# Eight turns written out in place of a loop, in a gated cross-attention and graph-attention kernel

### What is the reference?

```python
# x, ctx: 32 sequences x 128 tokens x 256; all float32
x = x + tanh(g_xattn) * cross_attention(layernorm(x), ctx)   # 16 heads of 16, band mask of +-64
nodes = {-1: layernorm(x)}
for c in range(6):                                            # a chain of six attention nodes
    q = ew[c, 0] * (nodes[in_q] @ We[eq] + be[eq])
    k = ew[c, 1] * (nodes[in_k] @ We[ek] + be[ek])
    v = ew[c, 2] * (nodes[in_v] @ We[ev] + be[ev])
    nodes[c] = act_w[c] * mha(q, k, v, Wq[c], Wk[c], Wv[c], Wo[c]) + q   # 8 heads of 32
x = x + tanh(g_ffn) * layernorm(nodes[5])
```

### What does the change do?

The steps of all eight jobs are put in one list per engine, each step with its job; the loops go. Steps that run ahead are left out in the last turn. The semaphores for the steps ahead go, each wait is for a constant, and a wait for a count that the same engine has already waited for is left out (`need`). On the DMA queue a result is stored 12 TensorE steps behind its turning back instead of at the end of the turn, the context is fetched at the step that used the one before, and the reloads and fetches of a ninth job are left out. The arithmetic on each tile stays the same.

```diff
+def whole(order):
+    steps = [st for st in order if st in AHEAD]
+    for turn in range(ITERS):
+        steps += [st._replace(job=turn + (st in AHEAD)) for st in order if turn + (st in AHEAD) < ITERS]
+    return steps
+
+STEPS = {engine: whole(ORDER[engine]) for engine in ORDER}
...
-        of_body = {name: sem(name) for name in SIGNALS}
-        of_ahead = {name: sem(f"{name}_ahead") for name in AHEAD_SIGNALS}
-        def at(name, it, st, shift=0):
-            return sig(name, st), due(name, it, st, shift)
+        signal = {name: sem(name) for name in SIGNALS}
+        def at(name, st):
+            return signal[name], WHEN[name, st]
+
+        def once(engine):
+            met = {}
+            def need(what, count):
+                if count > met.get(what.name, 0):
+                    engine.wait_ge(what, count)
+                    met[what.name] = count
+            return need
...
-            with sp.Fori(0, ITERS - 1) as it:
-                for z in range(CHAINS):
-                    fetch_ctx(it, z, it + 1)
-                for st in ORDER["pe"]:
-                    if st.kind == "cross_out":
-                        fetch_x(it, st.z, it + 1)
-                    if st in last_use:
-                        reload(it, *last_use[st])
-                for z in range(CHAINS):
-                    store(it, z)
...
+            STORE_BEHIND = 12
+            finished = []
+            for n, st in enumerate(STEPS["pe"]):
+                if st.kind == "v" and st.stage == CROSS and st.job + 1 < ITERS:
+                    sp.wait_ge(*at("ctx_split", st._replace(kind="split")))
+                    load_ctx(st.job + 1, st.z)
+                if st.kind == "cross_out" and st.job + 1 < ITERS:
+                    sp.wait_ge(*at("dve_took", st))
+                    load_x(st.job + 1, st.z)
+                if weight_of(st) and LAST_USE[st.job, weight_of(st)] == st:
+                    reload(st.job, *weight_of(st))
+                if st.kind == "turn_back":
+                    finished.append((n, st))
+                if finished and n == finished[0][0] + STORE_BEHIND:
+                    st = finished.pop(0)[1]
+                    store(st.z, st.job)
...
-                    pe.wait_ge(*at("scaled", it, Step("scale", z, st.stage, st.part)))
-                    for had, shift in users_before(st, TURNS, lambda other: number(other) % TURN_BANKS, before_loop):
-                        pe.wait_ge(*at("pt_ready", it, had, shift))
+                    need(*at("scaled", Step("scale", z, st.stage, st.part, st.job)))
+                    if u >= TURN_BANKS:
+                        need(*at("pt_ready", of_unit("turn_p", u - TURN_BANKS)))
...
-            for st in FIRST["pe"]:
-                step(0, st, True)
...
-            with pe.Fori(0, ITERS) as it:
-                for st in ORDER["pe"]:
-                    step(it + 1 if st in AHEAD else it, st)
+            for st in STEPS["pe"]:
+                step(st)
```

More of the change, by code:

```diff
@@ L39 @@
 AQ, AK, AV, AO = range(4)
-Step = namedtuple("Step", "kind z stage part")
+Step = namedtuple("Step", "kind z stage part job")
 def wiring():
@@ L122, in spell @@
     kind, part = (name[:-1], int(name[-1])) if name[-1].isdigit() else (name, 0)
-    return Step(NAMES.get(kind, kind), int(place[0]), int(place[1]), part)
+    return Step(NAMES.get(kind, kind), int(place[0]), int(place[1]), part, 0)
 AHEAD_KINDS = ("split", "moments", "normalize", "turn", "keys", "q", "v")
@@ L159 @@
          "pt_ready": "dve", "mixed": "pe", "out_high": "act", "out_taken": "dve"}
[L161 to L174, removed]
@@ L177 @@
[L177 to L184, removed]
+WHEN = {(name, st): n + 1 for name, kinds in SIGNALS.items()
+        for n, st in enumerate(st for st in STEPS[MAKER[name]] if st.kind in kinds)}
@@ L187 @@
+PROJ = [st for st in STEPS["pe"] if st.kind in ("edge",) + SIGNALS["projected"] and st.kind not in ("node_out", "last_out")]
+BANK = {st: n % PROJ_BANKS for n, st in enumerate(PROJ)}
+SCORES = [st for st in STEPS["pe"] if st.kind == "scores"]
+UNITS = [st._replace(kind="unit", part=G * st.part + n) for st in SCORES for n in range(G)]
+NUMBER = {st: n for n, st in enumerate(UNITS)}
+MIXES = [st for st in STEPS["pe"] if st.kind == "mix"]
 PROBS = 3
 def number(st):
-    return UNITS.index((st.z, st.stage, st.part))
@@ L195, in last_scores @@
[L195 to L213, removed]
@@ L216, in of_unit, with before, last_scores, last_unit @@
-def of_unit(kind, u):
[L217 to L223, removed]
+    return NUMBER[st._replace(kind="unit")]
+def of_unit(kind, u):
+    return UNITS[u]._replace(kind=kind)
+def before(st, users):
+    n = users.index(st)
+    return users[n - 1] if n else None
+def last_scores(z, s, job):
+    return [st for st in SCORES if (st.z, st.stage, st.job) == (z, s, job)][-1]
+def last_unit(kind, z, s, job):
+    return [st for st in UNITS if (st.z, st.stage, st.job) == (z, s, job)][-1]._replace(kind=kind)
@@ L226, in units_of, with out_step @@
 def units_of(s):
     return 2 * G if s == CROSS else G
[L231 to L242, removed]
+def out_step(z, s, job):
+    return Step("last_out" if s == STAGES else "node_out", z, s, 0, job)
@@ L245, in bank_of, with weight_of @@
+def weight_of(st):
+    if st.stage == CROSS:
+        return None
+    if st.kind in ("qh", "k", "v"):
+        return st.stage - 1, ("qh", "k", "v").index(st.kind)
+    if st.kind in ("edge", "node_out", "last_out"):
+        return st.stage - 2, WQ if st.kind == "edge" else WO
+    return None
+LAST_USE = {}
+for st in STEPS["pe"]:
+    if weight_of(st):
+        LAST_USE[st.job, weight_of(st)] = st
 def bank_of(st):
-    if st.kind in ("node_out", "last_out"):
-        st = Step("edge", st.z, st.stage, 0)
@@ L249, in bank_of @@
-    return PROJ.index(st) % PROJ_BANKS
-assert len(PROJ) % PROJ_BANKS == 0
+    return BANK[st._replace(kind="edge") if st.kind in ("node_out", "last_out") else st]
 def build(nc, a):
@@ L411, in rows_place @@
         def rows_place(st):
-            return CHAINS * (st in AHEAD) + st.z
+            return CHAINS * (st.job % 2) + st.z
         def on_all(dram, n):
@@ L420, in _, with load_x, load_ctx @@
         def _(sp):
[L421 to L425, removed]
+            def load_x(job, z):
+                sp.dma_start(x_in[z][:], x_v[job, z]).then_inc(x_loaded[z], 16)
+            def load_ctx(job, z):
+                sp.dma_start(ctx_t[z][:], ctx_v[job, z]).then_inc(ctx_loaded[z], 16)
             def stage(n):
@@ L481, in store @@
[L481 to L493, removed]
@@ L509, in _, with reload @@
-            for st in ORDER["pe"]:
[L510 to L515, removed]
+            def reload(job, c, w):
+                n, job_n = (c + 2, job) if c + 2 < NODES else (c + 2 - NODES, job + 1)
+                if job_n == ITERS:
+                    return
+                sp.wait_ge(*at("edged" if w == WQ else "projected", LAST_USE[job, (c, w)]))
+                place = w_in[n % 2][:, w] if w < IN else w_out[n % 2][:, w - IN]
+                kept = a["w_in"][n, :, w] if w < IN else a["w_out"][n, :, w - IN]
+                sp.dma_start(place.bitcast(F32), kept).then_inc(w_loaded[w][n % 2], 16)
@@ new lines, in store @@
+            def store(z, job):
+                sp.wait_ge(result_ready[z], job + 1)
+                sp.dma_start(out_v[job, z], result[z][:]).then_inc(stored[z], 16)
+            STORE_BEHIND = 12
[14 more added lines that the diff above has]
+                    store(st.z, st.job)
@@ L516, in _ @@
+            for n, st in finished:
+                store(st.z, st.job)
+            for z in range(CHAINS):
                 sp.wait_ge(stored[z], 16 * ITERS)
-                sp.wait_ge(x_loaded[z], 16 * (ITERS + 1))
-                sp.wait_ge(ctx_loaded[z], 16 * (ITERS + 1))
         @block.gpsimd
         def _(pool):
+            need = once(pool)
             for z in range(CHAINS):
@@ L544, in step @@
                 elif st.kind == "normalize" and st.stage == 1:
-                    pool.wait_ge(*at("normed", it, st))
+                    need(*at("normed", st))
                     nc.gpsimd.tensor_tensor(x1[z][:], x1[z][:],
@@ L558, in step @@
                     u = number(st)
-                    pool.wait_ge(*at("inv_ready", it, st))
+                    need(*at("inv_ready", st))
                     p = probs[:, u % PROBS]
                     nc.gpsimd.tensor_tensor(p, p, bcast(inv_sum[:, u % 4, :], G, SEQ),
[L562 to L567, removed]
-                    step(it + 1 if st in AHEAD else it, st)
+                                            ALU.mult).then_inc(signal["scaled"], 1)
+            for st in STEPS["pool"]:
+                step(st)
         @block.scalar
         def _(act):
+            need = once(act)
             act.wait_ge(scalars_in, 3 * 16)
@@ L587, in _, with take @@
                                      scale=scale_of(n)).then_inc(prep_high, 1)
-            def take(it, st, bias, out):
```

(154 more changed lines are left out.)

125 lines of the change are left out of this document (52 added, 73 removed).

### Where does the old version spend its time?

One profiled execution on the slowest core, in us unless ns is written; L12 is line 12 of the kernel. 1 busy time (PEld: TensorE's weight loads), 2 busy tenths in 40 slices (PEclk: granted clock), 3 DMA queues, 4 the chain that ended last, 5 costly groups with the idle time before them and its releaser, 6 DMA issues.

```text
span 1732.0 us, 50385 instructions
## 1 busy us (share of the span) xinstructions
PE 1530.9 (88%) x17624; PEld 1378.7 (80%) x17624; DVE 1145.6 (66%) x2634; ACT 1104.6 (64%) x5026; POOL 678.9 (39%) x661
## 2 busy tenths in 40 slices
PE   6567999889997999879997999979997899979997
PEld 5456898778986898768986898868986789858986
DVE  2346676676676766766676766766667766766666
ACT  2326677567765677657675767756766676756775
POOL 0023334433445334533445334442445334443344
PEclk8878999999998999999999999999999999999999
DMA  7930343114231233213331233213331133213400
GB/s 264 335 130 8 93 136 119 56 44 130 88 98 58 93 111 100 80 46 112 96 124 58 69 110 111 81 45 99 123 123 58 56 112 119 74 51 93 135 26 14
DMA packets 58628, 167.75 MB, mean 97 GB/s; under 512 B 6768, under 2 KB 16112, under 8 KB 58352
## 3 DMA queue, kind: packets, MB, share of 16 engines
q1 hardware_dynamic: 58352, 164.16, 29.5%
HBM read 144.22 MB, written 19.92 MB: 95 GB/s over the span
## 4 chain that ended last, share of the span: by engine, by line
PE 59%; issue 18%; POOL 8%; ACT 8%; DVE 4%; DMA 2%; SPq 0%; POOLq 0%; ACTq 0%; DVEq 0%
PE ps_proj L812 18%; PE ps_turn L966 9%; PE ps_proj L818 8%; POOL probs L561 6%; PE ps_score L956 6%; PE ps_proj L827 5%; PE ps_out L982 5%; ACT probs L633 5%; PE ps_proj L832 3%; PE ps_proj L849 2%; DMA probs_t<-wq_dram 1%; ACT node_t L593 1%; ACT qh_t L593 1%; DVE probs_t L791 1%; PE ps_score L845 1%
## 5 line engine op out<-in xcount | busy, mean ns | idle before, releaser
L633 ACT ACTIVATE probs<-ps_score,neg_max 128x128 f32<-128x128 f32 x2080 | 734.8, 398 | 283.2 <-DVE neg_max L783 281.8
L561 POOL TENSOR_TENSOR probs<-probs,inv_sum 128x512 f32<-128x512 f32 x520 | 540.2, 1042 | 919.0 <-DVE inv_sum L788 918.7
L633 ACT ACTIVATION_READ_ACCUMULATOR probs<-ps_score,neg_max 128x1 f32 x2080 | 495.1, 238 | 0.0
L791 DVE COPY probs_t<-ps_turn 128x512 f32<-128x512 f32 x520 | 355.1, 683 | 175.9 <-PE ps_turn L966 175.2
L783 DVE TENSOR_REDUCE neg_max<-ps_score 128x4 f32<-128x512 f32 x520 | 342.6, 680 | 134.1 <-PE ps_score L956 134.1
L966 PE MATMUL ps_turn<-ident,probs 128*128 128x128 f32 x2080 | 329.1, 281 | 74.0 <-DVE probs_t L791 38.3
L966 PEld LDWEIGHTS ps_turn<-ident,probs 128*128 128x128 f32 x2080 | 233.0, 142 | 116.6 <-POOL probs L561 92.7
L812 PE MATMUL ps_proj<-node_t,w_in 128*128 128x256 f32 x1536 | 228.8, 291 | 13.9 <-ACT node_t L593 11.8
L812 PEld LDWEIGHTS ps_proj<-node_t,w_in 128*128 128x128 f32 x1536 | 195.5, 189 | 27.9 <-ACT node_t L593 22.8
L956 PEld LDWEIGHTS ps_score<-k_t,qh_t 32*128 32x128 f32 x4160 | 134.9, 195 | 42.6 <-issue 27.4
L956 PE MATMUL ps_score<-k_t,qh_t 32*128 32x128 f32 x4160 | 160.0, 293 | 7.7 <-ACT qh_t L593 7.7
(11 more groups left out here) (100 smaller groups left out, 1946.2 us busy)
## 6 DMA issues: line engine op xcount, KB each, us to landing
w_in<-w_in_dram SPq DMA_DIRECT2D x138, 512.0 KB, 3.9
w_out<-w_out_dram SPq DMA_DIRECT2D x92, 512.0 KB, 4.2
w_in_dram<-node_t SPq DMA_DIRECT2D x12, 512.0 KB, 4.2
probs_t<-we_t_dram SPq DMA_DIRECT2D x18, 256.0 KB, 4.6
x_in<-x_dram SPq DMA_DIRECT2D x18, 256.0 KB, 2.7
ctx_t<-ctx_t_dram SPq DMA_DIRECT2D x18, 256.0 KB, 3.0
out_dram<-result SPq DMA_DIRECT2D x16, 256.0 KB, 3.2
w_in_dram<-w_in SPq DMA_DIRECT2D x6, 512.0 KB, 5.1
```

The source lines that it names most:

```text
L561: nc.gpsimd.tensor_tensor(p, p, bcast(inv_sum[:, u % 4, :], G, SEQ), ALU.mult).then_inc(sig("scaled", st), 1)
L633: last = nc.scalar.activation(probs[:, u % PROBS, i, :], ps_score[j][:, i * SEQ:(i + 1) * SEQ], ACT.Exp, bias=neg_max[:, u % 4, i:i + 1], ...
L791: nc.vector.tensor_copy(probs_t[z][:, st.part].rearrange("p i q -> p (i q)"), ps_turn[number(st) % TURN_BANKS][:]).then_inc(sig("pt_ready" ...
```

### How long did it take before?

| | |
|---|---|
| median of 3 runs | 1739.22 us |
| the profiled execution's own time | 1733.87 us |
| its span | 1732.0 us |
| busy: TensorE matmul, weight load | 1530.9 us (88%), 1378.7 us (80%) |
| busy: VectorE, ScalarE, GpSimd | 1145.6 (66%), 1104.6 (64%), 678.9 us (39%) |
| TensorE matmul busy in each 200 us from 170 to 1570 us | 181.0 to 182.3 us |
| mean granted clock of TensorE | 0.97 in 170 to 370 us, 0.98 later |
| DMA | 167.75 MB, 97 GB/s on average |
| "issue" in the chain that ended last | 18% of the span |

### Faster or slower?

Change in run time: -2.5%.

The written-out kernel takes 1696.89 us (median of 4 runs, 1695.02 to 1700.89) beside 1739.06 us for the kernel before on the same chip: a ratio of 0.9754, with a 95% interval of 0.9733 to 0.9774, or 42 us less. The profiled execution took 1695.64 us. First its page: the span, the busy times (time, share, instructions) and the DMA queues.

The account below looks back on a forecast made before the run. The prediction took TensorE to bound the eight turns, busy about 182 us of each 200. From 1739 us it took 33 for seams, 18 for waits and 15 for the ninth job, giving 1673 us, range 1650 to 1706.

Parts of the forecast that it names:

- the seams: Between turns: gap of 3.27 us plus 1.5 for slow matmuls, 4.8 us at each of seven seams, 33 us.
- the waits: Constant or removed waits need no register arithmetic; about half of TensorE's 27.4 us idle before scores and smaller groups: 18 us.
- the ninth job: Its projections, scores, turns and mix stand between the last real steps; removing them was counted as 15 us.
- the 1.5 us counted for them: Per seam, for band matmuls and head scores running slow after the loop's jump back, part of the 4.8 us.
- all four engines meet the seam and nothing hides it: Between turns: every engine has the same seam, so its cost is exposed; seven seams at 4.8 us give 33 us.
- The 30.2 us before the band: TensorE's weight loads idle on "issue" before the band; part of it was taken to be the seam.
- the steps removed ahead of the mix: Ninth-job steps ahead of the last real mix; with these removed, the tail term was counted as 15 us.
- The way to a slower end: Written-out instructions arrive late: three more 3.3 us stalls per turn cost 79 us, some 1803 us; slower given 0.04.
- Its first half: Of the slower end: the seam's 3.3 us is not the jump but the fetching of code.
- Its second half: Of the slower end: code-fetch stalls fall several times into each turn, three more per turn costing 79 us.

### Why was the prediction right in its sum's direction and missed one term?

The kernel was forecast at 1673 us with a range of 1650 to 1706 us, and took 1696.89: faster, as forecast, but by 42 us and not 66. It was inside the range because the range reached further up than down. All three terms of the sum were too high: the seams by 5 us, the waits by all of their 18, the ninth job by 4.

**The main cause.** Of the 42 us, some 28 come from the seven jumps back between turns, each of which stopped TensorE for about 3.3 us (22.7 us in all). The 28 are what the turns are shorter by in the two traces, 29.1 us, less 1.3 that belong to the ninth job; that job makes another 11, and the last 3 are not placed. With two turns in each pass of the loops, a turn that held a jump lasted 198.4 us and one that held none 194.1 us. Since both had register waits, the same steps and the old order of stores and fetches, the jump is the cause. What kind of jump it takes is told by three more readings. A jump over three or so instructions put at the same places left the time where it was (1694.18 against 1696.89 us). With TensorE alone in its loop the gaps and the time stayed (ratio 1.0001). And packets of instructions were all that moved on the DMA queues during the gap; the first of them, on the queue that brings TensorE's code, began 0.2 to 0.3 us after the last matmul in all seven gaps.

So it is the jump to far code, and the packets point to fetching that code. No run took the fetching away with the far jump kept, so this last link is the reading that fits all, and is not shown by itself; TensorE's packet is moving for only about 1.2 us of the 3.3, and what the rest of the gap goes to no trace shows. The Trainium skill has the fetching on its page "Runtime: NRT & Kernel Launch", section "Instruction fetch mechanics": a taken branch to a target outside the fetched code forces a DMA fetch before execution goes on. The trace agrees as far as it goes, with a packet of instructions in each gap of 3.0 to 3.6 us.

**The seam, forecast at 4.8 us a turn and 33 us in all.** The mechanism was right and the size a little high. The gap of 3.27 us went in full, and the matmuls right behind it run at full clock without the jump, but little of the 1.5 us counted for them was won: in both kernels TensorE waits 2.2 us for GpSimd and 1.7 us for VectorE a few us later, and after these waits the band and scores of the other chain now take 2.06 and 2.09 us, beside 2.06 and 1.47 before. The slow clock so cost this turn about 2.6 us in place of 3.1, an estimate from those times. The turns in mid-kernel are 3.65 us shorter.

**The statement that all four engines meet the seam and nothing hides it.** True of TensorE's jump, which comes first; the others' jumps hide behind it. With the others alone written out nothing was won. With TensorE alone written out 2 us a turn were won (1725.38 us against 1742.72), and the end of the seam was then set by VectorE's own jump: it started its maximum at 742.69 us, where the scores had been there at 740.98.

**The waits, forecast at 18 us.** This is the step that failed: "Waits that compare with a constant, or that are gone, need no register arithmetic ahead of them", of which half the 27.4 us that the weight loads idled on "issue" before the scores, with smaller groups like it, was counted as won. Nothing measurable was won. Issuing every wait again gave 1697.18 us, and turns with register waits ran in 194.1 us beside 194.5 us with constants. Idle before the scores, whatever its releaser, went from 0.33 to 0.30 us a time, so hardly any of it was that arithmetic. The 30.2 us before the band, which the prediction took to be the seam in part, were nearly all seam: 6.3 us of them are left.

**The ninth job, forecast at 15 us.** Right in kind, too large: about 11 us. Between the end of the last mix and the turning back of the result the forecast was right: some 5 us would be left of 12.3, and 5.3 were. That is 7 of the 15 us, so 8 were counted for the steps removed ahead of the mix, and there the traces show about 3 (2.0 us in the last turn and 1.3 in the one before it). Part of the gain was also paid back. With the filling work gone, the granted clock fell to its lower level, 1.2 GHz, for some 10 us near the end, and the mix took 1.94 us in place of 1.08. With the ninth job put back it took 1.08 us again. In the stretch behind the turning back, 1.6 us more were won.

**The way to a slower end, late code in a written-out program at 1803 us,** did not come. Its first half, that the seam's 3.3 us are the fetching of code, is what the runs point to. Its second half, such stalls in straight-line code, is what failed: the new kernel fetched fewer instruction packets, 211 in place of 276, and turns without a jump took 194 us with no such gap at their seams.

### What carries over to other kernels?

Look at the seam of a loop whose body is long: a gap of some 3 us on the leading engine with "issue" as its releaser, and packets of instructions in it, is the price of the jump, and it is paid once a pass. Two turns in each pass already buy about half of it. Writing out the engine that leads at the seam brings the most; the others bring something only once it is done (nothing alone, but with them a turn goes from 196.1 to 194.5 us). Do not count on any gain from turning register waits into constants or leaving met ones out, before a run shows that the engine's sequencer is what it waits for. Price removed filler work by the path that is left, and at the clock that TensorE will have when it is less busy.

### What did the runs show of the hardware?

- A jump back over a turn of code stops TensorE for 3.0 to 3.6 us (17 jumps in three kernels), a jump back over one wait for 0.1 to 0.3 us.
- In each of these gaps one packet of instructions on TensorE's queue begins within 0.6 us of the last matmul.
- In the last turn TensorE's granted clock fell after waits of only 0.6 to 1.2 us between short groups of matmuls. The stretches before and during the fall, in the written-out kernel (span, length, busy times of PE, PEld, DVE, ACT and POOL, granted clock, DMA share, GB/s):

```profile
1664.00:1671.00 7.00, 5.85 (x80) 4.84 (x72) 4.66 (x12) 5.52 (x28) 1.39 (x2) 1.00 0.01 2
1671.00:1681.00 10.00, 6.68 (x51) 5.03 (x52) 4.47 (x15) 2.46 (x12) 5.91 (x6) 0.54 0.09 28
```

In the kernel before, the corresponding stretch had TensorE busy 9.15 of 10 us at full clock:

```profile
1699.00:1709.00 10.00, 9.15 (x117) 7.81 (x116) 8.19 (x24) 6.59 (x35) 4.79 (x5) 1.00 0.01 2
```

- The idle of the weight loads before each group of scores is about 0.3 us whatever the waits: 0.33 us with register waits, 0.29 with constant waits and 0.30 with met ones left out.
